# A four-layer cross-attention and feed-forward stack: the last experts' short second products by column halves, and the maximum over partitions of the rounded phase by VectorE and TensorE

### What does this kernel compute?

```python
# layer 1: an 8-bit linear pair; the scale is taken from the maximum of the whole tensor
def quant_act_uint8(x):
    s = maximum(max(x), 1e-8) / 255.0
    return clip(round(x / s), 0, 255) * s, s
def quant_linear(x, w, b):                      # w by channel to int8, b to int32
    xq, s_in = quant_act_uint8(x)
    wq, s_w = quant_weight_int8_perchannel(w)
    return einsum('btd,fd->btf', xq, wq) + round(b / (s_in * s_w)) * (s_in * s_w)
h = relu(quant_linear(x, w1, b1))               # 256 -> 1024
y = quant_linear(h, w2, b2)                     # 1024 -> 256
...
# layer 3: 16 experts of 320 places each (ceil(1.25 * 4096 / 16)), F = 352
vals, idx = top_k(softmax(x_tokens @ router_w + router_b), 2)
...
expert_outputs = vmap(mlp)(expert_inputs, w_gate, w_up, w_down)   # silu(h @ wg) * (h @ wu) @ wd
output = x + mlp(x, sw_gate, sw_up, sw_down) + gathered.reshape(N, 2, d).sum(axis=1)
```

### What was edited?

The second products of places 256 to 319 are made twice as many, each 128 output columns wide. The first half of the output columns goes to partitions 0 to 63 of the bank, the second half to partitions 64 to 127, by the first and the last 64 columns of the array. ScalarE then evicts 128 partitions x 128 instead of 64 x 256, and GpSimd scatters 128 half rows of 128 values instead of 64 rows of 256. The four numbers that stand behind each token (its row, experts and gate) are loaded a second time to partitions 64 to 127, so that the rows of the results can be worked out there too; for those, the row is doubled and the number of the half is added.

In the rounded phase the maximum over partitions is no longer a GpSimd reduction. VectorE multiplies ones by the column of maxima, TensorE transposes that square, and VectorE reduces each row to its maximum.

```diff
--- before.py
+++ after.py
@@ -62,6 +61,8 @@
 Y2, Y3 = 2 * FAR2, 2 * FAR3
 E3, F3 = 16, 352
 CAP = 320
+REST = CAP - 2 * 128
+DH = 128
 F3T = [128, 128, 96]
 F1 = 1024
 FT1 = F1 // P
...
@@ -538,6 +538,7 @@
         x3_slots = nc.dram_tensor("x3_slots", (E3 * CAP + 2 * T, YW), F32, kind="Internal").ap()
         y2_back = nc.dram_tensor("y2_back", (Y2 + FAR2 + NTL * P, D), F32, kind="Internal").ap()
         y3_back = nc.dram_tensor("y3_back", (Y3 + FAR3 + 3 * E3 * P, D), F32, kind="Internal").ap()
+        y3_halves = y3_back.rearrange("n (h d) -> (n h) d", h=2)
 
 
         SHARED = ((0, 1), (2, 3))
...
@@ -1050,6 +1051,13 @@
                         last = pe.transpose(o[:, f * P:(f + 1) * P], v["wi2"][:, d, f * P:(f + 1) * P], identb[:])
                     last.then_inc(RA.filled, 1)
 
+                def rows_of_maxima(n):
+
+                    pe.wait_ge(xmax_made, n + 1)
+                    bk = RB.take(pe, p, "rows", n)
+                    pe.transpose(bk[:, 0:P], v["diagT"][:, n, :], ident[:]).then_inc(RB.filled, 1)
+
+                rows_of_maxima(0)
                 for n in range(NC + 1):
                     if n < NC:
                         c = n
@@ -1071,6 +1079,7 @@
                                 last = pe.matmul(bk[:], v["w1T"][:, k, f * P:(f + 1) * P], v["xT"][:, k, cs],
                                                  start=k == 0, stop=k == DK - 1)
                             last.then_inc(RC.filled, 1)
+                rows_of_maxima(1)
                 pe.wait_ge(diag_made, 1)
                 bk = RC.take(pe, p, "rowT")
                 for d in range(DK):
@@ -1196,7 +1205,7 @@
 
                 def tokens_of(e):
 
-                    pe.wait_ge(xe_loaded[e % 3], 16 * 2 * (e // 3 + 1))
+                    pe.wait_ge(xe_loaded[e % 3], 16 * 3 * (e // 3 + 1))
                     for d in range(DK):
                         bk = RP.take(pe, p, "xeT", e, d)
                         for i, n in enumerate((P, P, CAP - 2 * P)):
...
@@ -1213,15 +1222,21 @@
                     if e + 1 < E3:
                         tokens_of(e + 1)
                     pe.wait_ge(RQ.read, RQ.n(p, "up", e, 0, 2))
-                    for q, tiles in enumerate(((0, 1), (2,))):
-                        bk = RP.take(pe, p, "dn", e, q)
-                        for i in tiles:
-                            n = min(P, CAP - i * P)
-                            for m in range(3):
-                                fn = F3T[m]
-                                last = pe.matmul(bk[0:n, i % 2 * D:(i % 2 + 1) * D], v["hT"][0:fn, e % 2 * 3 + m, i * P:i * P + n],
-                                                 v["Wd"][s][0:fn, m, :], start=m == 0, stop=m == 2)
-                        last.then_inc(RP.filled, 1)
+                    bk = RP.take(pe, p, "dn", e, 0)
+                    for i in range(2):
+                        for m in range(3):
+                            fn = F3T[m]
+                            last = pe.matmul(bk[:, i * D:(i + 1) * D], v["hT"][0:fn, e % 2 * 3 + m, i * P:(i + 1) * P],
+                                             v["Wd"][s][0:fn, m, :], start=m == 0, stop=m == 2)
+                    last.then_inc(RP.filled, 1)
+
+                    bk = RP.take(pe, p, "dn", e, 1)
+                    for m in range(3):
+                        fn = F3T[m]
+                        for h in range(2):
+                            last = pe.matmul(bk[REST * h:REST * (h + 1), 0:DH], v["hT"][0:fn, e % 2 * 3 + m, 2 * P:CAP],
+                                             v["Wd"][s][0:fn, m, DH * h:DH * (h + 1)], start=m == 0, stop=m == 2)
+                    last.then_inc(RP.filled, 1)
 
                 s = (E3 + 1) % 3
                 pe.wait_ge(ew_loaded[s], 16 * EWN * ((E3 + 1) // 3 + 1))
...
@@ -1502,9 +1517,8 @@
                     bk = RP.get(act, p, "dn", e, 0)
                     act.activation(v["ye"][:, e % 3, 0, :], bk[:, 0:D], ACT.Identity, scale=v["w"][:, e, 0:1])
                     act.activation(v["ye"][:, e % 3, 1, :], bk[:, D:2 * D], ACT.Identity, scale=v["w"][:, e, 1:2]).then_inc(RP.read, 1)
-                    n = CAP - 2 * P
                     bk = RP.get(act, p, "dn", e, 1)
-                    act.activation(v["ye"][0:n, e % 3, 2, :], bk[0:n, 0:D], ACT.Identity, scale=v["w"][0:n, e, 2:3]).then_inc(RP.read, 1)
+                    act.activation(v["ye"][:, e % 3, 2, 0:DH], bk[:, 0:DH], ACT.Identity, scale=v["w"][:, e, 2:3]).then_inc(RP.read, 1)
                 for n in range(3 * 2 + 3 * E3, len(items)):
                     silu(v, n, CH)
 
...
@@ -1733,9 +1747,6 @@
                     continue
                 if L == 1:
                     norm(p, [NC - 1])
-                    for n in range(2):
-                        pool.wait_ge(xmax_made, n + 1)
-                        pool.partition_all_reduce(v["sc"][:, n:n + 1], v["m"][:, 60 + n:61 + n], P, RMAX).then_inc(xall_made, 1)
                     scales_on_diagonals(p)
                 if L < 2:
                     if L == 0:
...
@@ -1749,10 +1760,11 @@
                     continue
                 for e in range(E3):
                     pool.wait_ge(RP.read, RP.n(p, "dn", e, 1))
-                    for i in range(3):
-                        n = min(P, CAP - i * P)
-                        pool.indirect_dma_start(y3_back, bass.IndirectOffsetOnAxis(ap=v["dest"][0:n, e, i:i + 1], axis=0),
-                                                v["ye"][0:n, e % 3, i, :], None).then_inc(ye_back[e % 3], 16)
+                    for i in range(2):
+                        pool.indirect_dma_start(y3_back, bass.IndirectOffsetOnAxis(ap=v["dest"][:, e, i:i + 1], axis=0),
+                                                v["ye"][:, e % 3, i, :], None).then_inc(ye_back[e % 3], 16)
+                    pool.indirect_dma_start(y3_halves, bass.IndirectOffsetOnAxis(ap=v["dest"][:, e, 2:3], axis=0),
+                                            v["ye"][:, e % 3, 2, 0:DH], None).then_inc(ye_back[e % 3], 16)
 
 
         @block.vector
...
@@ -2178,8 +2190,10 @@
                 def scale(n):
 
                     st.wait()
-                    dve.sem_inc(xmax_made, 1)
-                    dve.wait_ge(xall_made, n + 1)
+                    dve.tensor_scalar(v["diagT"][:, n, :], ones[:], v["m"][:, 60 + n:61 + n], None, ALU.mult).then_inc(xmax_made, 1)
+                    bk = RB.get(dve, p, "rows", n)
+                    dve.tensor_reduce(v["sc"][:, n:n + 1], bk[:, 0:P], AX.X, ALU.max).then_inc(RB.read, 1)
+                    dve.wait_ge(RB.read, RB.emptied)
                     st.did(dve.tensor_scalar(v["sc"][:, 4 + n:5 + n], v["sc"][:, n:n + 1], 1e-8, 1.0 / 255.0, ALU.max, ALU.mult))
                     st.wait()
                     st.did(dve.reciprocal(v["sc"][:, 6 + n:7 + n], v["sc"][:, 4 + n:5 + n]))
...
@@ -2409,6 +2423,10 @@
                 st.wait()
                 st.did(dve.tensor_tensor(df, df, first, ALU.add))
                 st.wait()
+                if not by_tile:
+
+                    st.did(dve.tensor_scalar(df[:, 2:3], df[:, 2:3], 2.0, hmask[:, 1:2], ALU.mult, ALU.add))
+                    st.wait()
                 st.did(dve.tensor_copy(dest, df))
                 st.wait()
                 dve.sem_inc(dest_made, 1)
...
@@ -2657,7 +2675,8 @@
                     x = x3_slots[e * CAP:(e + 1) * CAP, :]
                     sp.dma_start(v["xe"][:, e % 3, 0:2, :], x[0:2 * P, :].rearrange("(t p) d -> p t d", p=P))\
                       .then_inc(xe_loaded[e % 3], 16)
-                    sp.dma_start(v["xe"][0:CAP - 2 * P, e % 3, 2, :], x[2 * P:CAP, :]).then_inc(xe_loaded[e % 3], 16)
+                    sp.dma_start(v["xe"][0:REST, e % 3, 2, :], x[2 * P:CAP, :]).then_inc(xe_loaded[e % 3], 16)
+                    sp.dma_start(v["xe"][REST:P, e % 3, 2, D:YW], x[2 * P:CAP, D:YW]).then_inc(xe_loaded[e % 3], 16)
 
                 for i in range(3):
                     expert_weights(i)
```

More of the change, by code:

```diff
@@ L34 @@
 AX = mybir.AxisListType
-RMAX = bass.bass_isa.ReduceOp.max
 P = 128
@@ L236, in build @@
         xmax_made = sem("largest_of_partition")
-        xall_made = sem("largest_of_all")
         xi_made = sem("x_rounded")
@@ L2507, in routed_experts @@
                         dve.wait_ge(RP.filled, RP.n(p, "dn", e - 2, 1))
-                    dve.wait_ge(xe_loaded[e % 3], 16 * 2 * (e // 3 + 1))
+                    dve.wait_ge(xe_loaded[e % 3], 16 * 3 * (e // 3 + 1))
                     destinations(v["first"][:, e], v["w"][:, e], v["df"][:, e], v["dest"][:, e], v["xe"][:, e % 3, :, D:YW],
```

### What did one profiled run look like?

How to read it: one execution, slowest core, us unless ns; L and a number is a source line. 1 busy time by engine, 2 the same in 40 slices (tenths; PEclk the granted TensorE clock), 3 DMA queues, 4 the chain that set the end, 5 groups by cost and what they waited for, 6 DMA issues and landing times.

```text
span 1443.6 us, 19446 instructions
## 1 busy us (share of the span) xinstructions
PE 1259.7 (87%) x6943; PEld 787.4 (55%) x6945; DVE 697.1 (48%) x1993; ACT 474.2 (33%) x895; POOL 281.6 (20%) x372
## 2 busy tenths in 40 slices
PE   4999979959999986479999779997599897999997
PEld 2555444334657661354554469996345455666664
DVE  5666263384355537667565542222736782222214
ACT  1254434411221226313444213332356531222220
POOL 5100010023000000212102432222432343222220
PEclk9699989969999997778999869999799998999999
DMA  9993010010000000000000477764300033444425
GB/s 245 260 280 99 1 55 0 0 59 0 1 0 0 1 22 12 1 2 19 1 2 30 142 209 215 217 209 137 114 1 1 31 112 109 150 152 148 150 73 176
DMA packets 106332, 124.04 MB, mean 86 GB/s; under 512 B 15394, under 2 KB 90782, under 8 KB 106238
## 3 DMA queue, kind: packets, MB, share of 16 engines
q1 hardware_dynamic: 99246, 103.92, 25.3%
q0 software_dynamic: 6992, 18.88, 3.5%
HBM read 73.92 MB, written 48.86 MB: 85 GB/s over the span
## 4 chain that ended last, share of the span: by engine, by line
PE 78%; DVE 8%; issue 6%; ACT 3%; POOL 1%; DMA 1%; SPq 1%; another core or an unknown queue 0%; DVEq 0%; POOLq 0%; ACTq 0%
PE bank L1146 9%; PE bank L798 5%; PE bank L724 5%; PE bank L1180 5%; PE bank L1222 5%; PE bank L1189 5%; PE bank L707 4%; PE bank L818 4%; PE bank L859 3%; PE bank L1001 3%; PE bank L862 3%; PE bank L911 2%; PE bank L665 2%; PE bank L956 2%; PE bank L1011 1%
## 5 line engine op out<-in xcount | busy, mean ns | idle before, releaser
L1146 PE MATMUL bank<-scratch 128*128 128x320 f32 (+3 forms) x480 | 153.8, 478 | 0.6 <-issue 0.6
L1639 POOL TENSOR_SCALAR rstd<-mv 128x4 f32<-128x4 f32 x36 | 8.8, 246 | 642.0 <-DVE mv L1770 626.8
L1989 DVE TENSOR_REDUCE scratch<-bank 128x2 f32<-128x308 f32 x256 | 104.0, 472 | 56.5 <-PE bank L798 56.2
L1146 PEld LDWEIGHTS bank<-scratch 128*128 128x128 f32 (+1 forms) x480 | 87.1, 185 | 61.8 <-issue 30.5
L1293 ACT ACTIVATE scratch<-bank 128x512 f32<-128x512 f32 x192 | 99.1, 603 | 62.2 <-PE bank L825 48.4
L2498 DVE TENSOR_TENSOR scratch<-scratch,bank 128x320 f32<-128x320 f32 (+3 forms) x60 | 31.4, 525 | 171.1 <-PE bank L1146 159.3
L798 PE MATMUL bank<-scratch 32*128 32x308 f32 x512 | 81.9, 520 | 3.8 <-DVE scratch L1989 1.7
L724 PE MATMUL bank<-weights,scratch 128*128 128x256 f32 x320 | 75.7, 393 | 8.0 <-DVE scratch L1942 3.1
L1262 ACT ACTIVATE scratch<-bank 128x512 f32<-128x512 f32 x56 | 31.6, 601 | 154.2 <-PE bank L665 153.7
L1180 PEld LDWEIGHTS bank<-scratch 128*128 128x128 f32 x624 | 77.3, 195 | 2.6 <-issue 0.7
L1180 PE MATMUL bank<-scratch 128*128 128x128 f32 x624 | 77.6, 279 | 0.3 <-issue 0.3
(11 more groups left out here) (381 smaller groups left out, 2216.9 us busy)
## 6 DMA issues: line engine op xcount, KB each, us to landing
scratch<-in_L_ffn_W SPq DMA_DIRECT2D x47, 512.0 KB
x_slots<-zeros SPq DMA_DIRECT2D x1, 17680.0 KB, 77.7
scratch<-y_back SPq DMA_DIRECT2D x16, 512.0 KB, 7.5
scratch<-in_L_ffn_w_gate SPq DMA_DIRECT2D x16, 352.0 KB
scratch<-in_L_ffn_w_up SPq DMA_DIRECT2D x16, 352.0 KB
x_slots<-zeros SPq DMA_DIRECT2D x1, 5200.0 KB, 95.6
scratch<-x_slots SPq DMA_DIRECT2D x39, 130.0 KB, 3.2
y_back<-zeros SPq DMA_DIRECT2D x1, 4352.0 KB, 39.6
```

Of the source, the lines that this page charges most:

```text
L1146: last = pe.matmul(bk[0:fn, 0:n], w[s][:, k, m * P:m * P + fn], moving(k), start=k == 0, stop=k == DK - 1)
L1989: dve.tensor_reduce(v["mx"][:, TPC * c + t, r, 2 * m:2 * m + 2], bk[:, 0:2 * M].rearrange("p (e k) -> p e k", k=M), AX.X, ALU.max)\
```

### How fast was the old version?

| what | before |
|---|---|
| median of 3 runs | 1432.57 us |
| profiled execution | 1445.63 us |
| its span | 1443.6 us |
| granted TensorE clock, mean | 0.922 |
| TensorE busy | 1259.7 us (87%) |
| VectorE busy | 697.1 us (48%) |
| ScalarE busy | 474.2 us (33%) |
| GpSimd busy | 281.6 us (20%) |

### What was expected?

TensorE was taken to bound the last experts, and GpSimd's reduction to sit on the chain in the rounded phase. 1432.6 - 13.5 (rounded phase) - 8 (last experts) = about 1411 us, range 1404 to 1421.

### What happened to the run time?

The edit saved 0.61% of the run time.

| | before | after |
|---|---|---|
| median, five runs each | 1430.58 us | 1422.43 us |
| ratio of the two | | 0.9939, 95% interval 0.9925 to 0.9954 |
| span of the profiled execution | 1443.6 us | 1419.2 us |

The prediction was 1411 us with a range of 1404 to 1421 us.

The account below looks back on a forecast made before the run.

Parts of the forecast that it names:

- 13.5 in the rounded phase: Rounded phase: 5.7 us off at the first reduction, matmuls after the diagonals 8 us earlier; together put at 13.5 us.
- 8 in the last experts: Last experts: twelve narrow second products take 0.9 us instead of 1.41, 0.5 us less per expert, 8 us over 16.
- the two column halves run side by side, and what they are worth: Last experts' second products: halves overlap, weight load limits each to about 75 ns, saving 8 us over 16 experts.
- the added load, the wider scatter and one more VectorE step stay off the path: Last experts: the extra load, wider scatter and added VectorE step are off the path; no cost was counted.
- the first reduction's wait shrinks by 5.7 us: Rounded phase, first maximum: product, transpose and short reduction take 1.2 us against 6.9, so 5.7 us go.
- the 6.71 us ahead of GpSimd's product, behind the second reduction, are GpSimd leaving the reduction, so that 8 us more go with it: Rounded phase, after the second reduction: 6.71 us is the cost of leaving that instruction; diagonals and matmuls come 8 us earlier.
- what is saved ahead of a stage is saved at the end: Whole kernel: the rounded phase's 13.5 us and the last experts' 8 us were subtracted in full from 1432.6 us.
- The strongest way to end slower: 6.71 us gap stays, halves run serially (+1.5 us), last experts' clock 0.92 (+9 us): 1437 us; slower by over 0.2%: 0.02.

### Why was the prediction wrong?

The direction was right and the size was not: 21.5 us were forecast (13.5 in the rounded phase, 8 in the last experts), 8 us were measured. The main cause of the measured gain is the column halves. They alone take 8.0 us off (ratio 0.9944, interval 0.9922 to 0.9965), and the traces show 10 us less in the last experts. The new maximum alone takes 1.3 us off (0.9991, interval 0.9979 to 1.0003), of the 13.5 forecast for it.

- **That the two column halves run side by side, and what they are worth: right.** Forecast were about 75 ns for each narrow product and 8 us in all, from products of this kernel that already use column halves. Measured were 67 ns and (11.88 - 11.25) x 16 = 10.1 us. The page TensorEngine Tiling (Array Packing) of the Trainium skill, section Tiling Modes, says that tiles of 128 x 64 are two and that different tiles can load and multiply in parallel; the trace agrees (six wide instructions 1.41 us, twelve half as wide 0.81).
- **That the added load, the wider scatter and one more VectorE step stay off the path: right.** From the first of the last experts to the end the kernel with the halves alone took 226.0 us against 236.0, the whole gain of the products.
- **That the first reduction's wait shrinks by 5.7 us: right.** From VectorE's step ahead of the reduction over partitions to the scale it was 6.99 us and is 1.2 us. At the second maximum, where nothing was put down, the new way takes 0.7 us longer (1.22 us against 0.54). The profile of before has a change of GpSimd's configuration at 539.0 us, 7 us before the reduction ran. The page GPSIMD Engine Reference of the Trainium skill, section 2.1 Instruction dispatch, names about 6 us for the first call of freshly loaded code; the wait of 6.5 us in the chain agrees in size.
- **That the 6.71 us ahead of GpSimd's product, behind the second reduction, are GpSimd leaving the reduction, so that 8 us more go with it: wrong, and the largest miss.** (The 8 us were also more than the wait, and 5.7 and 8 make 13.7, not 13.5.) The wait went, and 0.8 us were gained there: from GpSimd's first small cast to the matmuls that use its diagonals it was 14.58 us and is 13.75. A second hold stood in its place. GpSimd's small steps were held by VectorE's four instructions of 4096 elements, which round the hidden rows, and took 2.16, 2.25, 2.13 and 2.52 us, three of them ending within 0.05 us of one of the four. With VectorE made to wait for the diagonals, the same steps took 0.20, 0.18, 0.20 and 0.61 us, the whole way 5.87 us, the diagonals came 7 us earlier, and the kernel took 1415.1 us. The whole rounded phase gained 6.1 us and not 13.5. It could be read in the trace of before: the product after the gap ended at 591.48 us, VectorE's last long rounding at 591.43. The page SBUF — State Buffer of the Trainium skill, section SBUF: two separate sides, says that VectorE in some modes and GpSimd share a pair of ports under an exclusive lock and that the loser blocks fully; the durations here agree. What filled the 6.71 us themselves is argued, not shown: they stand in the traces with the reduction and not in those without, behind a second change of configuration at 582.5 us, and no run kept the reduction and moved VectorE's rounding away.
- **That what is saved ahead of a stage is saved at the end: wrong for the rounded phase.** Its 6.1 us were 1.3 us in the time. Behind it comes an attention in which TensorE got 0.77 of its clock before and 0.70 after (0.68 with the new maximum alone); its half-speed time grows from 27 to 41 us. That is worth 7 us at full speed, part of which comes back later: the part of the kernel between the rounded phase and the third layer's last expert took 385.2 us in both traces with the new maximum, and 379.8 and 382.7 us in two with the old (a third took 392.8). By these traces the granted clock takes back 2.5 to 5.4 of the 6.1 us. With 135 needless transposes that keep TensorE busy while it waits, that part took 378.3 to 379.2 us with either, and the new maximum was worth 4.95 us (1421.7 against 1416.8 us). So the clock is a cause of the loss, and filling the waits restores most of the gain.
- **What sets that clock is shown in part.** In the changed kernel two half-speed stretches, at 574 to 594 and 615 to 632 us of the span, lie over TensorE's waits of 15.7 and 7 us; with those waits filled by the transposes they shrink to 10 us and vanish, and the kernel took 1415.6 us. The page TensorE: Matmul & The Clock Gate of the Trainium skill, Part 1, has an idle array at the half rate until activity releases it; these two stretches agree. A third, at 639 to 662 us, comes while TensorE is busy and stays 20.5 us long. The length of the waits doesn't decide it either: they were 20.2 and 7 us before, with less half-speed time behind them.
- **The strongest way to end slower** put the 6.71 us down to another cause in GpSimd, which came half true, and expected a clock of 0.92 in the last experts, where the changed kernel was granted 1.00.

How much the clock takes on average isn't settled. A delay of 6.4 us put back before the first maximum cost 5.9 us (give or take 3), although the attention's clock returned to 0.77; the taking back is not a fixed function of when the phase ends.

### What carries over to other kernels?

When a small step takes many times its usual time and ends together with a long instruction of another engine, that engine holds it, whatever else fills the wait ahead of it: before pricing the removal of the first cause, look at what ended at the same moment. Short products in two column halves of the array took 0.81 us in place of 1.41 for the same work, all of it gained where TensorE is the limit. Price a saving ahead of a TensorE stage by that stage's granted clock too, and measure it by medians of each half of a change, not by two profiles.

### What did the runs show of the hardware?

- GpSimd steps over 2 elements per partition took 2.13 to 2.25 us while VectorE ran over 4096 elements, and 0.18 to 0.20 us with VectorE waiting.
- Products of 128 x 64 weights and 128 moving columns, alternating between the two halves, came every 67 ns; the same with 256 columns on one half every 235 ns.
- 135 transposes whose result nobody reads, in TensorE's waits, raised the granted clock of the 45 us around them from 0.73 to 0.89 and of the next 60 us from 0.70 to 0.83, and the kernel got 7 us faster.
- One kernel's profiled executions differed by 10 us in a stretch that was the same code (392.8 and 382.7 us), with 75 and 65 us of half speed in it.
